# A four-block transformer kernel: the turn of the negated maxima one unit later in the first attention

**Profiler page.** One profiled execution on the slowest core, in us unless ns is written; L12 is line 12 of the kernel. 1 busy time (PEld: TensorE's weight loads), 2 busy tenths in 40 slices (PEclk: granted clock), 3 DMA queues, 4 the chain that ended last, 5 costly groups with the idle time before them and its releaser, 6 DMA issues.

```text
span 686.5 us, 10256 instructions
## 1 busy us (share of the span) xinstructions
PE 618.3 (90%) x3676; PEld 475.1 (69%) x3676; DVE 369.2 (54%) x817; ACT 370.7 (54%) x631; POOL 142.9 (21%) x212
## 2 busy tenths in 40 slices
PE   2699888988699999999999999999888889999996
PEld 2475455554378788888888787787566757888885
DVE  6677667767583534425546435534478545343332
ACT  4326757556875746546657435545766574243232
POOL 9633265243650000000000000001256121000000
PEclk9769999999999999999999999999999689999999
DMA  7321120112021030210303330000253000000000
GB/s 228 97 72 26 26 64 11 49 49 95 1 93 63 0 123 0 81 44 0 124 21 73 81 135 2 2 0 2 55 178 95 2 2 1 1 31 1 32 31 31
DMA packets 21969, 34.66 MB, mean 50 GB/s; under 512 B 4640, under 2 KB 13216, under 8 KB 21920
## 3 DMA queue, kind: packets, MB, share of 16 engines
q1 hardware_dynamic: 19648, 30.51, 14.2%
q0 software_dynamic: 1984, 3.44, 2.2%
q10 hardware_dynamic: 288, 0.07, 0.0%
HBM read 18.93 MB, written 2.10 MB: 31 GB/s over the span
## 4 chain that ended last, share of the span: by engine, by line
PE 77%; DVE 9%; POOL 5%; ACT 5%; issue 4%; DVEq 0%; ACTq 0%; POOLq 0%
PE SC L1167 28%; PE PV L1167 26%; PE PV L1187 5%; PE SC L1302 4%; PE AUX L1167 4%; PE AUX L1274 4%; DVE NM L1051 2%; DVE O L1059 2%; ACT XN L760 2%; PE AUX L1230 2%; PE PV L1274 1%; DVE ST L969 1%; POOL RSTD L630 1%; POOL QG L659 1%; PE AUX L1352 1%
## 5 line engine op out<-in xcount | busy, mean ns | idle before, releaser
L911 DVE TENSOR_TENSOR HL<-HF,HH 128x512 fp32r<-128x512 f32 x120 | 83.7, 697 | 154.1 <-ACT HH L857 153.8
L815 ACT ACTIVATE PB<-SC 77x1024 f32<-77x1024 f32 x96 | 94.4, 1015 | 46.2 <-PE SC L1302 45.9
L857 ACT ACTIVATE HH<-PV 128x512 fp32r<-128x512 f32 x96 | 57.3, 597 | 66.7 <-PE SC L1167 66.7
L852 ACT ACTIVATE HF<-PV 128x512 f32<-128x512 f32 x96 | 57.4, 597 | 54.9 <-PE PV L1167 53.0
L630 POOL TENSOR_TENSOR RSTD<-RSTD,NHALF 128x4 f32<-128x4 f32 x16 | 17.4, 1089 | 321.8 <-DVE RSTD L982 321.7
L1167 PE MATMUL PV<-XH,WAH 128*128 128x512 f32 x192 | 77.7, 405 | 1.1 <-DVE O L1059 1.1
L1167 PE MATMUL SC<-HH,WBH 128*128 128x512 f32 x192 | 76.2, 397 | 0.0
L1167 PE MATMUL SC<-HH,WBL 128*128 128x512 f32 x192 | 75.7, 394 | 0.0
L1167 PE MATMUL PV<-XL,WAH 128*128 128x512 f32 x192 | 75.3, 392 | 0.0
L1167 PE MATMUL PV<-XH,WAL 128*128 128x512 f32 x192 | 75.3, 392 | 0.0
L1167 PE MATMUL SC<-HL,WBH 128*128 128x512 f32 x192 | 74.9, 390 | 0.0
(11 more groups left out here) (231 smaller groups left out, 1207.0 us busy)
## 6 DMA issues: line engine op xcount, KB each, us to landing
QG<-QH SPq DMA_DIRECT2D x96, 64.0 KB, 2.0
WSA<-in_wa SPq DMA_DIRECT2D x6, 1024.0 KB, 5.0
WSB<-in_wb SPq DMA_DIRECT2D x12, 512.0 KB, 6.9
QG<-QL SPq DMA_DIRECT2D x48, 64.0 KB, 2.0
X<-in_x SPq DMA_DIRECT2D x4, 512.0 KB, 6.2
QG<-QH POOLq DMA_DIRECT2D x32, 64.0 KB, 2.2
out_x<-X SPq DMA_DIRECT2D x4, 512.0 KB, 2.6
QG<-QL POOLq DMA_DIRECT2D x16, 64.0 KB, 2.2
```

The source lines that it names most:

```text
L815: act.activation(probs(n)[0:S, :, :], SC[0:S, n % 2, :, :], ACT.Exp, scale=SCALE[a]).then_inc(exp_done, 1)
L852: act.activation(HF[s % 2][:, :], PV[:, s % 2, :], ACT.Gelu_apprx_tanh)
L857: act.activation(HH[s % 2][:, :], PV[:, s % 2, :], ACT.Gelu_apprx_tanh).then_inc(act_done, 1)
L911: return dve.tensor_tensor(dst, raw, hi.bitcast(F32), ALU.subtract)
```

**Starting point.**

| what | value |
|---|---|
| median of 3 runs | 688.55 us (688.33 to 688.72) |
| profiled execution, its own time | 690.06 us |
| span of its trace | 686.5 us |
| TensorE matmul busy | 618.3 us (90%) |
| VectorE busy | 369.2 us (54%) |
| ScalarE busy | 370.7 us (54%) |
| GpSimd busy | 142.9 us (21%) |
| chain that ended last: TensorE, VectorE, GpSimd, ScalarE, issue | 77%, 9%, 5%, 5%, 4% |

**Task.**

```
# block 1: differential attention over the context, 16 head pairs of 8 values
q, k = (x_norm @ Wq.T), (ctx @ Wk.T)         # 32 heads of 8
att = softmax(q @ k.T / sqrt(8))             # per head, 77 keys
out = (att[even] - lam * att[odd]) @ v       # 16 values per pair
x = x + tanh(g) * out
# block 2: 8 zones of gelu(x Wa) Wb, the top 3 of a router for each batch element
# block 3: attention with 16 heads of 16, with an output projection
# block 4: silu(x Wg) * (x Wu), then Wd
```

**Patch.** In the loop of `plan()` over the tiles of the first attention, both `negmax` steps of an iteration are entered one unit later: the second half's of tile j after unit 4, 6, 6 and 5 (before: 3, 5, 5 and 4), and the first half's of tile j+1 after unit 13 (before: 12). The `max` steps keep their places.

```diff
         last = (3, 5, 5, 4)[j]
         fillers = [(maxima(0, j, 1) if j else second[10:], 0, last)]
-        side.setdefault(last, []).append(("negmax", 0, j, 1))
+        side.setdefault(last + 1, []).append(("negmax", 0, j, 1))
         if j + 1 < J:
             fillers.append((maxima(0, j + 1, 0), 6, 12))
-            side.setdefault(12, []).append(("negmax", 0, j + 1, 0))
+            side.setdefault(13, []).append(("negmax", 0, j + 1, 0))
             side.setdefault(6 if j else 3, []).append(("q_move", 0, j + 1, 1))
```

**Outcome.** The kernel needs nearly the same time, 0.45% less.

The changed kernel took 686.12 us (median of 20 runs, 683.46 to 690.91); the kernel before took 689.30 us (20 runs, 686.59 to 693.94). The ratio is 0.9955, 95% interval 0.9939 to 0.9971: 3.1 us faster (2.0 to 4.2 us by the interval). The span of the profiled execution fell from 686.5 to 684.2 us.

What follows compares the result with a forecast made beforehand. The prediction took TensorE to bound the first attention. Gains of 2.8 (tile ends), 0.5 (ScalarE) and 0.2 us (fourth tile) summed to 3.5 us less than 688.55 us, about 685.1 us, range 683.5 to 687.6 us.

Steps and rivals of the forecast that it cites:

- The main cause: First attention: TensorE stops for VectorE's last maximum before a turn; four of seven moved turns wait 0.93 to 0.94 us.
- the waits at the ends of the first three tiles vanish, 2.8 us: Ends of the first three tiles, first attention: TensorE's three waits ahead of the turn should vanish, gaining 2.8 us.
- ScalarE gains as well, 0.5 us: ScalarE's copy of the turned maxima no longer waits for TensorE ahead of the next normalisation and exponentials; 0.5 us allowed.
- in the fourth tile the wait is mostly traded for a new one, 0.2 us gained: Fourth tile: 0.93 us wait mostly traded for one at the ninth unit, rows landing about 171.0 us; 0.2 us gained.
- 3.2 us had been summed: Lateness of the maxima: turn, ScalarE's copy (0.59 us) and first transfer landing (about 2.0 us), some 3.2 us together.
- in the first three tiles the ninth unit comes late enough: First three tiles: the ninth unit comes over 4 us after the turn's new place, against some 3.2 us of lateness.
- three units were held to be enough: Tile ends: three units remain after the moved turn, held enough for the maxima's copy and transfers, some 3.2 us.
- behind this stage the gain is kept: After the first attention the work is a chain on TensorE, so the stage's gain of 3.5 us is kept.

**Why the sum was right and its terms were not.**

The kernel ended 3.1 us faster and 3.45 us were forecast. The direction, the range and the sum held; of the 1.0 us between the 685.1 us forecast and the 686.12 us measured, 0.75 us is the kernel before, whose median rose from 688.55 us (3 runs) to 689.30 us (20 runs). The main cause held in one part: TensorE no longer stops for VectorE's last maximum ahead of a turn. But what such a stop was worth was mis-sized at every place, and it was luck that the errors cancelled.

The main cause of the measured gain: at the end of the third tile and in the fourth tile, a multiplication of probabilities by values stood behind a turn that waited 0.93 to 0.94 us, and VectorE's work on those values is what the rest of the tile waits for. With the values ahead of the turn that work starts earlier, and the two places gave 1.60 and 1.55 us. The other changes nearly cancel: 0.62 and 0.06 us gained at the first two ends, 0.58 us lost in the middle of the third tile. With only the three tile ends moved the kernel took 687.59 against 688.93 us (ratio 0.9970), with the fourth tile moved as well 685.59 against 689.56 us (0.9938).

**Step: "the waits at the ends of the first three tiles vanish, 2.8 us".** They vanished, and were worth 0.62, 0.06 and 1.60 us, 2.28 us in all, by the distance between the same two groups of value matmuls around each end before and after. At the first two ends ScalarE sets the pace: its copy of the turned maxima stood ahead of the next normalisation and idled 0.51 us until the turn was done. ScalarE's timeline of the kernel before, at the first and second ends:

```profile
70.46 0.59 ACT L802 ACTIVATE NMT<-AUX 16x512 fp32r<-16x512 f32 x1 [0.51 <-PE AUX L1285]
70.96 2.06 ACT L760 ACTIVATE XN<-X,RSTD 128x256 f32<-128x256 f32 x4
...
113.44 0.59 ACT L802 ACTIVATE NMT<-PV 16x512 fp32r<-16x512 f32 x1 [0.51 <-PE PV L1285]
113.94 2.06 ACT L760 ACTIVATE XN<-X,RSTD 128x256 f32<-128x256 f32 x4
```

And of the changed kernel:

```profile
69.63 2.06 ACT L760 ACTIVATE XN<-X,RSTD 128x256 f32<-128x256 f32 x4
71.60 1.01 ACT L815 ACTIVATE PB<-SC 77x1024 f32<-77x1024 f32 x1
72.50 0.57 ACT L802 ACTIVATE NMT<-AUX 16x512 fp32r<-16x512 f32 x1
...
112.54 2.08 ACT L760 ACTIVATE XN<-X,RSTD 128x256 f32<-128x256 f32 x4 [0.44 <-POOL RSTD L633]
```

At the first end the normalisation follows the exponential at once: 0.51 us of idle time gone, 0.62 us gained. At the second it waits 0.44 us for GpSimd's factor (`POOL RSTD`) in place of 0.51 us for the turn, and 0.06 us remain. Two kernels show that this is ScalarE's doing. With only ScalarE's copy moved the first end gained the same 0.62 us with TensorE's order as before; with only TensorE's turn moved both ends became 1.1 to 1.2 us longer (a part of it at the first end by a lower clock) and the kernel 1.7 us slower (ratio 1.0025, 1.0009 to 1.0041).

At the third end no normalisation follows, but the router: the values of units 10 and 11, then VectorE's work on them and the router's. The values no longer stand behind the turn, as TensorE's timeline shows, first of the kernel before, then of the changed one:

```profile
150.06 0.60 PE L1285 MATMUL PV<-ident,NM 128*16 128x128 f32 x4 [0.94 <-issue]
150.58 0.63 PE L1316 MATMUL AUX<-POOLED,W 128*64 128x1 f32 x8
...
151.80 1.07 PE L1187 MATMUL PV<-PB,V 128*32 128x256 f32 x16
```

```profile
149.88 1.07 PE L1187 MATMUL PV<-PB,V 128*32 128x256 f32 x16
150.88 0.61 PE L1285 MATMUL AUX<-ident,NM 128*16 128x128 f32 x4
```

The profile names nobody for this wait ("issue"), but VectorE's last maximum ended at 149.95 us, 0.11 us ahead of the turn. TensorE's wait (0.94 us) and the turn (0.52 us from its start to the router's first matmul) are 1.46 us of the 1.60. With only TensorE's turn moved this end gained 1.33 us, with only ScalarE's copy moved it gained nothing.

**Step: "ScalarE gains as well, 0.5 us" on top.** It was counted beside TensorE's wait. At the first end the two are the same time seen on two engines, so they must not be added.

**Step: "in the fourth tile the wait is mostly traded for a new one, 0.2 us gained".** The new wait came: 0.64 us at the ninth unit, the scores starting 1.92 us after SyncE issued the maxima's transfers. That agrees with the 2.0 us to landing of the query's transfers in the profile, and from the turn to the scores it was 3.18 us where 3.2 us had been summed. The Trainium skill, "DMA: Bandwidth & Descriptors", section "Anatomy of one DMA — SWDGE (gpsimd) path", has about 2.0 us as the fixed part of a transfer that GpSimd issues; these were issued by SyncE and took about as long. But the wait was off the path. The tile gained 1.55 us, because it is set by a chain that starts at the values of units 2 and 3, now in front of the turn. The chain of waits of the changed kernel (start, us, what), in this tile:

```profile
163.80 0.94 PE SC L1302 x4
164.74 1.04 PE PV L1187 x16
165.81 0.73 DVE O L1059
...
166.91 0.61 DVE ST L969 x2
...
168.57 0.95 DVE WBL L1096
...
170.29 1.13 POOL RSTD L630
...
172.23 1.48 ACT XN L760 x3
...
176.02 1.00 ACT PB L815
...
179.13 0.73 PE SC L1302 x2
```

It runs from TensorE's values through VectorE's transpose (`O`), the statistics and a zone weight's low part to GpSimd, ScalarE's normalisation and an exponential, and comes back to TensorE only at 179.13 us. The scores at 168.85 us with their wait are not in it. In the kernel before, these values stood here:

```profile
168.11 1.07 PE L1187 MATMUL PV<-PB,V 128*32 128x256 f32 x16
```

From the start of unit 4's scores to these values were 2.55 us before (165.56 to 168.11 us) and 1.03 us after (163.64 to 164.67 us): 1.52 us, of which the wait is 0.93 us and the turn 0.35 us. With the fourth tile's turn moved alone the tile was 1.56 us shorter, and with the tile ends moved too 1.53 us.

**Step: "in the first three tiles the ninth unit comes late enough".** Right: TensorE has no wait for transfers there. At the tile ends, where three units were held to be enough, it has none either, but at the third end nothing is to spare. There the changed kernel's chain of waits runs through the transfers, issued at 152.13 us and landed at 153.99 us, and the fourth tile's first scores start at 154.03 us, just as TensorE comes free. What was missed is the third tile: the turn takes a bank behind two maxima instead of ahead of them, the next maximum waits 1.82 us for VectorE, and the values of units 4 and 5 stand behind that one. This stretch was 0.58 us longer than before. Only about 0.1 us of it is the order's by two kernels that had a clock of 1.00 there (13.77 us with only the first three middles moved, 13.65 us with only the tile ends moved); the rest came where the clock stood at 0.83, and is not separated further. With the first three middles moved alone the kernel stood at 1.0003 (0.9986 to 1.0021).

**Step: "behind this stage the gain is kept".** Up to the end of the zones it was: ScalarE's copies of the sums run from 306.4 to 483.7 us before and from 302.9 to 480.2 us after, 3.5 us earlier both times. In the second attention the two profiled executions then differ by their clocks. By 516 us the changed kernel was 0.8 us behind (granted clock 0.87 against 1.00 from 480 to 520 us), and by 587 us it was 2.3 us ahead again (0.98 against 0.85 from 560 to 580 us). Over 20 runs each the gain was 3.1 us.

Open: with the fourth tile's turn moved alone, the time did not show the tile's 1.56 us (ratio 1.0007). Its 12 traced executions had a mean span of 687.5 us and a mean granted clock of 0.9590, the 31 of the kernel before beside them 687.0 us and 0.9644, so 2.1 us are missing. Over 50 traced executions of the kernel before a straight line gives 2.5 us of span for 0.01 of clock, so by this estimate 1.35 us for that difference; some 0.7 us stay unexplained. Why this order should draw a lower clock was not tried.

**What to carry to other kernels.**

A wait on the busiest engine is worth what the work behind it passes on: follow the chain from the step that the wait holds up (here the values, not the turn) and see which engine comes back last. A step in a shared plan has a place on every engine's queue, and moving it has a separate price on each; read both timelines, and don't add an idle time of one engine to the wait of another that is the same time. A new wait on the busiest engine may be free, if its next wait is for someone else.

**What the runs showed of the hardware.**

The span of one kernel varied more between executions than the change moved it, and the granted clock varied with it: 50 traced executions of the kernel before have spans from 684.8 to 690.9 us and mean clocks from 0.951 to 0.970, and longer spans go with lower clocks (correlation -0.82). Nor is it spread evenly. TensorE in 136 to 146 us (us, busy, count, clock, DMA share, GB/s), before and with the tile ends alone:

```profile
136.00:146.00 10.00, 7.84 (x51) 0.83 0.34 83
```

```profile
136.00:146.00 10.00, 8.05 (x59) 1.00 0.33 80
```

In the kernel with the tile ends moved on TensorE alone, 74 to 78 us, after TensorE had waited 2.17 us for the normalisation at 73.54 us:

```profile
74.00:78.00 4.00, 4.00 (x26) 0.57 0.01 4
```

In the first row's kernel the two score matmuls of a unit took 1.03 us at 139.16 us, in the second row's kernel 0.63 us at 137.93 us. Ahead of them TensorE had waited for VectorE's maxima in both, 0.79 and 0.68 us in the first row's kernel, 0.81 and 0.68 us in the second's. So a difference of half a microsecond in such a stretch says nothing of the order of work, while the distances compared here repeat within 0.1 us for the same order where the granted clock was 1.00. The Trainium skill, "TensorE: Matmul & The Clock Gate", section "What's actually happening", has the slow state as the default that activity releases; the third row above agrees, a clock of 0.57 right behind a wait of 2.17 us. Why the other two orders, which waited alike, got different clocks is not shown here.
